# Where and when feed-forward weights are prepared: pieces spread over two attention stages, DVE's order changed in the first, and two moves between engines

## The diff under test

- Nine pieces stay in the first attention, in turns -1, 0, 2, 4, ... 14, and six go to the second, in turns 2, 4, ... 12, with buffers of their own; there the transposes use the two rotating PSUM banks of the projections, four squares at a time.
- In the first attention's turn DVE does the maxima and the subtraction (softmax_a) ahead of the piece's scales, and the residual and the norm's statistics ahead of the piece's rounding.
- The first attention's normalisation (a_xn) goes from DVE to ACT, with a shift that POOL works out.
- In the second attention PE transposes the values (turn_v) ahead of the last two parts of attend, with two buffers for them, and ACT keeps them earlier.
- In the product stage the up tiles that POOL scaled go to ACT.

The diff, cut to its core (the methods of BlockPieces are those of BlockWeights, renamed and counted from the first piece of the stage):

```diff
+class BlockPiecesInBanks(BlockPieces):
+
+
+
+    def banks(self, n):
+        return (self.squares(n) + 3) // 4
+
+    def banks_until(self, n):
+        return sum(self.banks(u) for u in range(n))
+
+    def steps_of(self, dve, n):
+        r, width = self.shape(n)
+        dve.wait_ge(self.step, n * self.STEPS + 4)
+
+        if n >= 2:
+            dve.wait_ge(self.turned, self.banks_until(n - 1))
+        self.nc.vector.tensor_tensor(self.blocks(self.rnd, n), self.blocks(self.nat, n),
+                                     self.over_blocks(self.inv[0:r, 0:width // self.BLK], n), ALU.mult).then_inc(self.nat_used, 1)
+
+    def keep_bank(self, act, n, j, place):
+        act.wait_ge(self.turned, self.banks_until(n) + j + 1)
+
+        if n >= 2:
+            act.wait_ge(self.low_kept, n - 1)
+        lo, hi = 4 * j, min(4 * j + 4, self.squares(n))
+        whole, m = self.whole[:, n % 2], self.first + n
         if m < IT:
+            ins = self.nc.scalar.copy(whole[:, lo:hi, 0:tile_rows(m)], place[:, 0:hi - lo, 0:tile_rows(m)])
+        elif hi < IT:
+            ins = self.nc.scalar.copy(whole[:, lo:hi, :], place[:, 0:hi - lo, :])
         else:
+            self.nc.scalar.copy(whole[:, lo:hi - 1, :], place[:, 0:hi - 1 - lo, :])
+            ins = self.nc.scalar.copy(whole[0:LAST, hi - 1, :], place[0:LAST, hi - 1 - lo, :])
         ins.then_inc(self.whole_kept, 1)
...
@@ -353,7 +412,7 @@
         oT = s.sb("oT", [P, 2, DC, P], F16)
         norm = Norm(nc, s)
 
-        blocks.work(s, full[:, :, :].rearrange("p c n -> p (c n)"))
+        blocks = BlockPieces(nc, s, weights, first_blocks, block_turns, full[:, :, :].rearrange("p c n -> p (c n)"))
 
 
         ps_r = s.ps("ps_r", [P, 2, DC, P])
@@ -421,7 +480,7 @@
 
 
         def prepared(t):
-            return t if 0 <= t < BlockWeights.TOTAL else None
+            return blocks.at(t)
 
         def split_piece(t):
             return prepared(t - 2)
@@ -453,8 +512,9 @@
                 blocks.load(sp, 1)
                 for turn in range(2, NT + 1):
                     load(turn)
-                    if 2 <= turn - 2 < BlockWeights.TOTAL:
-                        blocks.load(sp, turn - 2)
+                    for n in range(2, len(block_turns)):
+                        if turn == max(2, min(NT, block_turns[n - 2] + 4)):
+                            blocks.load(sp, n)
                     if turn > XR:
                         norm.store(sp, x_out, turn - XR - 1, turn - XR)
                 for turn in range(NT - XR + 1, NT + 1):
@@ -670,7 +730,10 @@
                         pairs(t + 2)
                     if real(t + 1):
                         exps(t + 1)
+                    if real(t - 1):
+                        norm.normed_on_scalar(act, t - 1)
                     if split_piece(t) is not None:
+                        act.wait_ge(blocks.whole_kept, split_piece(t) + 1)
                         blocks.high(act, split_piece(t))
 
             @block.vector
@@ -715,6 +778,8 @@
 
                 def residual(turn):
                     dve.wait_ge(proj_ready, turn)
+                    if turn > 1:
+                        dve.wait_ge(norm.xn_ready, turn - 1)
                     nc.vector.scalar_tensor_tensor(norm.y[:, :], bank("y", turn).rearrange("p c n -> p (c n)"), SPLIT ** -2,
                                                    xt[:, turn % XR, :], ALU.mult, ALU.add).then_inc(norm.y_ready, 1)
 
@@ -738,16 +803,16 @@
                         o_low(t - 1)
                     if real(t + 3) and t + 3 > 1:
                         x_low(t + 3)
+                    if real(t + 1):
+                        softmax_a(t + 1)
                     if prepared(t) is not None:
                         blocks.scales(dve, prepared(t))
                         blocks.steps_of(dve, prepared(t))
-                    if real(t + 1):
-                        softmax_a(t + 1)
+                    if real(t - 1):
+                        residual(t - 1)
+                        norm.moments(dve, t - 1)
                     if prepared(t) is not None:
                         blocks.rounded_steps(dve, prepared(t))
-                    if real(t - 1):
-                        residual(t - 1)
-                        norm.vector(dve, t - 1)
                     if real(t + 1):
                         softmax_b(t + 1)
                 norm.end(dve, NT)
@@ -781,10 +846,10 @@
                     if split_piece(t - 1) is not None:
                         blocks.low(pool, split_piece(t - 1))
                     if real(t - 1):
-                        norm.root(pool, t - 1, m_half)
+                        norm.root_and_shift(pool, t - 1, m_half)
                     if real(t + 1):
                         normalised(t + 1)
-                pool.wait_ge(blocks.low_kept, BlockWeights.TOTAL)
+                pool.wait_ge(blocks.low_kept, len(block_turns))
 
 
 class Quant:
...
@@ -832,7 +897,7 @@
         nc.gpsimd.partition_all_reduce(self.all[:, :], self.mine[:, :], P, RMAX).then_inc(self.step, 1)
...
@@ -857,7 +922,7 @@
         q = s.sb("q", [P, 2, NBLK, QH, W])
         kp = s.sb("kp", [P, 2, D + W])
         vp = s.sb("vp", [P, D + W])
-        vT = s.sb("vT", [P, 2, 4, P])
+        vT = s.sb("vT", [P, 2, 2, 4, P])
         dots = s.sb("dots", [P, 4, SLOTS, SPAN])
         pr = s.sb("pr", [P, 2, 4, SLOTS, SPAN])
         mx = s.sb("mx", [P, 4, SLOTS])
@@ -866,6 +931,7 @@
         pT = s.sb("pT", [P, 2, 4, 4, P])
         o = s.sb("o", [P, 4, 8, W])
         norm = Norm(nc, s)
+        blocks = BlockPiecesInBanks(nc, s, weights, first_blocks, block_turns)
 
         ps_s = s.ps("ps_s", [P, 4, SLOTS, SPAN])
         ps_o = s.ps("ps_o", [P, 2, 8, QH, W])
@@ -907,9 +973,17 @@
         def real(turn):
             return 1 <= turn <= NT
 
-        order = [(what, t + ahead) for t in TURNS for what, ahead in USES if real(t + ahead)]
+        def turned_piece(t):
+            return blocks.at(t - 2)
+
+        order = []
+        for t in TURNS:
+            order += [(what, t + ahead) for what, ahead in USES if real(t + ahead)]
+            if turned_piece(t) is not None:
+                order += [("block", blocks.banks_until(turned_piece(t)) + j) for j in range(blocks.banks(turned_piece(t)))]
         emptied = {"q": (q_ready, 1, 0), "k": (k_ready, 1, 0), "v": (v_ready, 1, 0),
-                   "va": (vT_ready, 2, -1), "vb": (vT_ready, 2, 0), "y": (norm.y_ready, 1, 0)}
+                   "va": (vT_ready, 2, -1), "vb": (vT_ready, 2, 0), "y": (norm.y_ready, 1, 0),
+                   "block": (blocks.whole_kept, 1, 1)}
 
         def bank(what, turn):
             return ps_w[:, order.index((what, turn)) % 2, :]
...
@@ -949,6 +1023,9 @@
                     if turn > CR:
                         sp.wait_ge(v_done, turn - CR)
                     sp.dma_start(ct[:, turn % CR, :], rows(ctx, turn - 1)).then_inc(ct_in[turn % CR], 16)
+                    for n in range(len(block_turns)):
+                        if n < 2 and turn == 3 or n >= 2 and turn == max(3, min(NT, block_turns[n - 2] + 4)):
+                            blocks.load(sp, n)
                     if turn > XR:
                         norm.store(sp, x_out, turn - XR - 1, turn - XR)
                 for turn in range(NT - XR + 1, NT + 1):
...
                                                start=True, stop=True, tile_position=(32 * i, 32 * r))
                     if half == 1:
                         mm.then_inc(o_done, 1)
@@ -1056,11 +1133,16 @@
                         attend(t - 1, 0, 1)
                     if real(t):
                         turn_probs(t)
+                    if real(t):
+                        turn_v(t)
                     if real(t - 1):
                         attend(t - 1, 1, 0)
                         attend(t - 1, 1, 1)
-                    if real(t):
-                        turn_v(t)
+                    if turned_piece(t) is not None:
+                        for j in range(blocks.banks(turned_piece(t))):
+                            use = blocks.banks_until(turned_piece(t)) + j
+                            wait_for_bank(pe, "block", use)
+                            blocks.turn(pe, turned_piece(t), bank("block", use).rearrange("p (c n) -> p c n", n=P), ident, 4 * j, 4 * j + 4)
 
             @block.scalar
...
@@ -1086,11 +1168,11 @@
                     nc.scalar.activation(vp[:, LEFT:LEFT + D], bank("v", turn), ACT.Identity, bias=bias[:, 2:3]).then_inc(v_ready, 1)
 
                 def keep_turned_v(turn):
-                    if turn > 1:
-                        act.wait_ge(o_done, 2 * (turn - 1))
+                    if turn > 2:
+                        act.wait_ge(o_done, 2 * (turn - 2))
                     for u, what in enumerate(("va", "vb")):
                         act.wait_ge(v_turned, 2 * (turn - 1) + u + 1)
-                        nc.scalar.copy(vT[:, u, :, :].rearrange("p c n -> p (c n)"), bank(what, turn)).then_inc(vT_ready, 1)
```

(82 more changed lines are left out.)

123 lines of the change are left out of this document (61 added, 62 removed).

## The program it belongs to

```python
def reference(x, ctx_4096, ...):
    x = _layernorm(x + _L0_attn_ref(x, L0_attn_Wq, L0_attn_Wk, L0_attn_Wv, L0_attn_Wo), axis=-1)
    x = _layernorm(x + _L0_xattn_ref(x, ctx_4096, L0_xattn_Wq, ...), axis=-1)
    x = _layernorm(x + _L0_ffn_ref(x, L0_ffn_w_gate, L0_ffn_w_up, L0_ffn_w_down), axis=-1)
    ...

def _L0_attn_ref(x, Wq, Wk, Wv, Wo):        # 32 heads of 16, 8 of keys and values, 64 rows a batch
    xq, xk = apply_rotary_emb(xq), apply_rotary_emb(xk)
    scores = jnp.einsum('bqhd,bkhd->bhqk', xq, xk) / math.sqrt(HEAD_DIM)
    scores = jnp.where(causal[None, None], scores, -jnp.inf)
    probs = jax.nn.softmax(scores.astype(jnp.float32), axis=-1)
    out = jnp.einsum('bhqk,bkhd->bqhd', probs, xv)
    return out.reshape(b, s, N_HEADS * HEAD_DIM) @ Wo

def _L0_xattn_ref(x, cond, Wq, bq, Wk, bk, Wv, bv, Wo, bo):    # 8 heads, a window of 16 keys
    dots = jnp.einsum('bhdt,bhdtw->bhtw', qh, k_win) * scale
    attn = jax.nn.softmax(dots, axis=-1)
    out = jnp.einsum('bhtw,bhdtw->bhdt', attn, v_win)
    return _pointwise(Wo, bo, out)

def _L0_ffn_ref(x, w_gate, w_up, w_down):   # w_gate, w_up 1376 x 512, w_down 512 x 1376
    def block_qdq_weight(w, block=32, bits=4):
        wb = w.reshape(out_f, in_f // block, block)
        scale = jnp.maximum(jnp.max(jnp.abs(wb), axis=-1, keepdims=True) / 7, 1e-12)
        return jnp.clip(jnp.round(wb / scale), -8, 7) * scale
    up = act_qdq(jnp.einsum('bsh,ih->bsi', xq, block_qdq_weight(w_up)))
    gate = act_qdq(jnp.einsum('bsh,ih->bsi', xq, block_qdq_weight(w_gate)))
    gate = act_qdq(gate * fixed_qdq(sigmoid(gate), 1 / 65536))
    return jnp.einsum('bsi,hi->bsh', act_qdq(gate * up), block_qdq_weight(w_down))
```

## Where the time went without the edit

| what | value |
|---|---|
| median of 3 runs | 1535.03 us |
| the profiled execution, its own time | 1535.1 us |
| its span, core 2, the slowest of 8 (1515.9 to 1533.3) | 1533.3 us |
| PE, DVE, ACT, POOL busy over the span | 74%, 69%, 44%, 25% |
| 0 to 416 us, first attention: PE, DVE, ACT, POOL busy | 291.7, 308.2, 166.2, 170.8 us |
| granted TensorE clock there | 0.78 |
| 489 to 739 us, second attention: PE, DVE, ACT, POOL busy | 220.0, 182.5, 140.4, 61.5 us |
| granted TensorE clock there | 0.94 |
| first residual of the 16 tiles, first and last start: first attention | 91.4, 416.0 us |
| the same, second attention | 489.6, 739.0 us |

### Profiler output for the unedited kernel

One profiled execution on the slowest core, in us unless ns is written; L12 is line 12 of the kernel. 1 busy time (PEld: TensorE's weight loads), 2 busy tenths in 40 slices (PEclk: granted clock), 3 DMA queues, 4 the chain that ended last, 5 costly groups with the idle time before them and its releaser, 6 DMA issues. The chain is left out here.

```text
span 1533.3 us, 34171 instructions; the slowest of 8 cores (1515.9 to 1533.3 us)
## 1 busy us (share of the span) xinstructions
PE 1136.2 (74%) x14792; PEld 693.3 (45%) x14792; DVE 1065.0 (69%) x1583; ACT 670.4 (44%) x1009; POOL 382.9 (25%) x259
## 2 busy tenths in 40 slices
PE   3578778777669998898399999930065989489957
PEld 1355555445337666666144444410033757133445
DVE  2788888887436877766667569969815898777723
ACT  2344344334326655654122268956404554134411
POOL 0345345354402222222000022219400011210210
PEclk9788777786658999998599999975567998758979
DMA  4111111100020111100210012234246465322000
GB/s 126 42 43 35 56 46 40 65 33 15 22 73 24 52 45 46 58 31 24 65 34 28 1 62 93 95 129 152 67 130 189 141 180 164 87 70 60 14 35 15
DMA packets 51154, 103.02 MB, mean 67 GB/s; under 512 B 7132, under 2 KB 10940, under 8 KB 49628
## 3 DMA queue, kind: packets, MB, share of 16 engines
q1 hardware_dynamic: 51004, 100.84, 21.0%
HBM read 78.54 MB, written 22.28 MB: 66 GB/s over the span
## 5 line engine op out<-in xcount | busy, mean ns | idle before, releaser
L1348 PE MATMUL f0g_ps_w<-f0g_xqT,f0w_wgu 128*128 128x512 f16 (+1 forms) x1056 | 235.1, 384 | 6.2 <-ACT f0g_up L1388 4.9
L1348 PEld LDWEIGHTS f0g_ps_w<-f0g_xqT,f0w_wgu 128*128 128x128 f16 (+1 forms) x1056 | 106.2, 101 | 130.9 <-ACT f0g_up L1388 7.7
L531 PE MATMUL a_ps_s<-a_ident,a_pr 128*128 128x128 f32 x256 | 55.1, 406 | 75.1 <-DVE a_sc L705 75.1
L1223 POOL TENSOR_TENSOR c_pr<-c_pr,c_rs 128x1024 f32<-128x1024 f32 x32 | 60.5, 1912 | 173.0 <-DVE c_rs L1164 173.0
L482 PE MATMUL a_ps_qkv<-a_w_all,a_xT 128*128 128x512 f16 (+1 forms) x384 | 81.7, 378 | 15.1 <-DVE a_xT L57 15.1
L1688 PE MATMUL f0d_ps_y<-f0w_wd,f0d_op 128*128 128x512 f16 (+1 forms) x66 | 17.3, 431 | 99.5 <-DVE f0d_op L1702 99.5
L531 PEld LDWEIGHTS a_ps_s<-a_ident,a_pr 128*128 128x128 f32 x256 | 49.9, 217 | 83.2 <-issue 83.1
L999 PEld LDWEIGHTS c_ps_s<-c_kp,c_q 32*64 32x64 f32 x4096 | 71.0, 144 | 23.0 <-issue 23.0
L999 PE MATMUL c_ps_s<-c_kp,c_q 32*64 32x32 f32 x4096 | 75.9, 228 | 5.3 <-issue 5.2
L1099 ACT ACTIVATE c_pr<-c_dots 128x1024 f32<-128x1024 f32 x32 | 33.8, 1057 | 104.8 <-DVE c_dots L1154 104.8
L634 ACT ACTIVATE a_pr<-a_sc 128x2048 f32<-128x2048 f32 x16 | 30.6, 1912 | 106.4 <-DVE a_sc L705 106.4
(11 more groups left out here) (334 smaller groups left out, 2823.7 us busy)
## 6 DMA issues: line engine op xcount, KB each, us to landing
up_scratch<-f0g_up SPq DMA_DIRECT2D x40, 256.0 KB, 2.1
f0p_up<-up_scratch SPq DMA_DIRECT2D x10, 1024.0 KB, 4.7
a_stage<-in_latent_q SPq DMA_DIRECT2D x8, 1024.0 KB, 9.5
a_stage<-in_latent_o SPq DMA_DIRECT2D x8, 1024.0 KB, 9.7
c_xt<-x_after SPq DMA_DIRECT2D x18, 256.0 KB, 3.3
c_ct<-in_ctx SPq DMA_DIRECT2D x18, 256.0 KB, 3.9
x_after<-c_xn SPq DMA_DIRECT2D x18, 256.0 KB, 2.5
a_xt<-in_x SPq DMA_DIRECT2D x16, 256.0 KB, 2.7
```

What stands on the lines that cost most here:

```text
L531: mm = pe.transpose(ps_s[:, j, a, :, :].rearrange("p e k -> p (e k)"), pr[:, turn % 2, h:h + 2, :].rearrange("p e k -> p (e k)"), ident[:, :])
L1223: nc.gpsimd.tensor_tensor(part, part, per_row(rs, g).unsqueeze(2).broadcast_to([P, 2 * SLOTS, SPAN]), ALU.mult).then_inc(probs_ready, 1)
L1348: mm = pe.matmul(ps_w[0:r, bank, :], wgu[:, a, m, c, it * P:it * P + r], xqT[:, b, c, bass.ds(g * D, D)], start=(c, a, b) == products[0], ...
```

## Expected

It took DVE to set the first attention's turn, with a PE loop as floor after the change. 1535 - 48 (first attention) + 12 (second attention, net) - 5 (product stage) = 1494 us, range 1470 to 1516.

## Measured

The kernel now needs 1.4% less time.

The changed kernel takes 1522.1 us (median of 5 runs) against 1535.03 us; two of the five were disturbed (a lower clock on one half of the chip), and over the others the ratio to the kernel before is 0.9864, with a 95% interval of 0.9815 to 0.9913: 1.4% faster, some 21 us.

A forecast was written before the change was run, and what follows sets the result against it.

The forecast's parts named there:

- forecast 48 us saved: First attention: DVE sets the turn; mean turn falls from 23.0 to 19.7 us, 3.3 us saved fifteen times, about 48 us.
- floor of 17.5 us for a turn: First attention: PE's 13.8 us from probability transposes to scores, plus about 4.6 us maxima and subtraction, allow no turn below 17.5 to 18.7.
- forecast to hold up the next copy by 2 us: First attention, piece's turn: ScalarE's norm waits for statistics behind the piece and delays the next copy of probabilities by 2 us.
- forecast 24 us more: Second attention: six pieces, each adding 4 us beyond DVE's free time, cost 24 us.
- DVE has 4.5 us free: Second attention: DVE is busy 12.2 of a turn's 16.7 us, so 4.5 us can absorb part of a piece's 7 us.
- forecast 12 us less: Second attention: the value transposes moved earlier fill part of PE's idle time and save 12 us.
- PE's 30 idle us: Second attention: PE is busy 14.7 us of each 16.7 us turn; the 30 us idle over fifteen turns counted as fillable.
- forecast 5 us less: Product stage: seven of POOL's passes go to ScalarE, which had 33 us free, saving 5 us.
- strongest way to a slower kernel: Second-attention pieces cost 9 us six times, 54 us; first attention gains only 15 us; about 1574 us; any slowdown 0.04.

## Review

### Why the prediction was right in direction and twice too large

**The main cause.** The change spreads the preparation of the weights, 15 pieces, over two attention stages. Its gain is the six pieces taken out of the first attention, 62 us, and two thirds of it are lost again in the second attention, 43 us, by the same pieces and by the new place of the transposes of the attention values. With all 15 pieces put back into the first attention, and all else of the change kept, that stage took 326.4 us, as before the change (323.7), against 264 us with nine pieces; the whole kernel was then 1.4% slower than before. So the spreading is worth some 43 us of the whole time, and all the rest of the change together costs some 22 us. The second attention grew from 247.4 to 290.4 us. The kernel came out at 0.9864 of the time before, about 21 us faster, where 41 us (1494 us) were forecast. By this ratio it takes 1514 us, at the upper end of the forecast range of 1470 to 1516; the median of its five runs, 1522.1 us, lies outside.

**First attention, forecast 48 us saved, measured 54 us (60 on the cores at a clock of 0.88 and above).** The size was near by luck, as the parts of the sum were off and made up for each other. It took 23.0 us for each of fifteen turns and 19.7 us after the change, a stage of some 295 us; on core 2 the turns were 21.6 us long on average before (the last three 15.1, 14.9 and 12.2 us), and 17.6 us after. A piece's DVE passes ahead of the maxima cost 5.9 us before; behind them they cost 3.0 us, as two small scale steps no longer run beside POOL (1.40 and 1.78 us became 0.18 and 0.12). The Trainium skill says in "SBUF — State Buffer", section "SBUF: two separate sides", that VectorE and GpSimd share one pair of ports, which the instruction that starts first holds to its end while the other blocks, where VectorE's instruction is of a form that takes this pair. The trace agrees with it: the steps of 1.40 and 1.78 us ended within 0.05 us of POOL's pass beside them, and a third such step took 2.40 us beside a POOL pass and 0.19 us with POOL idle. The forecast's floor of 17.5 us for a turn was too high: it took PE's transposes at 3.65 us, the length at the lower clock. PE's waits ahead of these transposes fell from 64.9 to 10.6 us over the stage of core 2, it was granted a clock of 0.88 instead of 0.75, the same transposes took 1.94 us, and a turn without a piece 15.2 us.

**The norm on ScalarE, forecast to hold up the next copy by 2 us in a piece's turn, measured 5.2 us.** The mechanism was right and mis-sized. PE waited 41.2 us in 8 waits for that copy over the stage, 2.0 us before the change. In 11 turns ScalarE's wait ended with the norm's shift from POOL (28.0 us), which follows the statistics; in 4 turns it ended with a store (21.7 us), which was not foreseen: the norm waits until the previous tile is stored, and SyncE issues that store behind the load of the next piece, which waits for DVE. With all 15 pieces in this stage, issuing the store first took 12 us off it. Put back on DVE, in a kernel with nine pieces there, the norm made the stage 7 us shorter (264 to 256.9).

**Second attention, the pieces: forecast 24 us more, measured 36 us alone.** The failed step is "DVE has 4.5 us free" in a turn. That idle time was real, but most of it is one wait, of 2.65 us in a turn, inside the loop that sets the turn: DVE's subtraction and residual, PE's projections and attend behind them, ScalarE's first heads, DVE again. Work put at the turn's end comes ahead of the subtraction and does not shorten this wait: on core 2 it was 37.8 us over the stage before, 41.2 us in the changed kernel, and 41.4 us with the transposes of the values put back. Only the smaller wait, for PE's scores, shrank (13.8 to 8.5 us). A part of the cost goes with the clock: PE idled 4.34 us behind the piece and then ran at 1.2 GHz, and its probability transposes went from 1.97 to 3.67 us. How the 36 us divide between the two is not shown. DVE's passes moved to where DVE waits and POOL is idle took the wait for ScalarE down to 16.7 us and gave 24 of the 43 us back, with the same work on PE and ScalarE. The rounding alone moved there gave nothing back: the wait for ScalarE fell to 30.3 us, and the one for PE's scores grew to 28.1 us. Why PE's scores came so late there stays open.

**Second attention, the value transposes: forecast 12 us less, measured 25 us more where no piece stands beside them, 6.5 us more with the pieces (one profiled execution each).** This step failed by its sign. It counted PE's 30 idle us in the stage as time to be filled. Moved up, the transposes left PE less busy at the turn's end (1.67, 1.34 and 1.64 us in three stretches of 2 us); the granted clock fell from 1.00 to 0.50 there and the next two projections took 3.88 us for 2.14. Over the stage these projections and the scores kept PE busy for 28 us more, and DVE waited 27 us more for scores. With the transposes and their copies back and no piece in the stage it took 247.8 us again, at a clock of 0.96. "TensorE: Matmul & The Clock Gate" in the Trainium skill, Part 1, has the array's clock halved or restored by how busy the array has been; the three stretches and the fall to 0.50 behind them agree.

**Product stage, forecast 5 us less, measured 5.2 us less** for product and down together: POOL's busy time fell from 56.7 to 26.9 us, DVE's multiply from a median of 3.68 to 2.28 us, and ScalarE became the busiest engine there with 63.8 us. No run undid this move alone; in all seven kernels with it the stretch took 98.0 to 99.6 us.

**Not in the forecast.** The first residual came 8.6 us earlier. It came at 80.9 us also with all pieces in the first attention, and with the norm back on DVE, so neither the spreading nor the norm's move alone brought it. The stretch between the attentions grew by 3.7 us; with no piece in the second attention and all else kept it was 72.6 us for 75.4, so most of that growth is the first piece there. By the median of the cores the kernel gained 25 us; the slowest core, which the metric takes, gained 13 us in the profiled execution, as core 0 took 419.5 us behind the feed-forward where the others took at most 405.9, in a part that the change does not touch. The forecast had no term for such a difference between cores.

The forecast had named as its strongest way to a slower kernel that each piece goes whole into its turn of the second attention while the first attention gains little. The larger part of it happened nearly as told: 54 us more in the second attention was its price, and 43 us came. It did not decide, because the first attention gave back 54 to 60 us and not 15.

### What to carry to other kernels

Idle time of an engine inside the loop that sets a turn is not free: before work is put into such a turn, follow the wait back, and if it leads to the engine's own earlier instruction, the work belongs in that wait and not in front of that instruction. When an instruction moves earlier or to another engine, look up every semaphore it waits for, stores too, and what stands ahead of the one that releases it in the DMA queue's order. And price PE's instructions at both clock levels: a reorder that thins PE's work for a few microseconds can cost more than the wait it fills.

### What the runs showed of the hardware

- Moving eight transposes of 0.13 us each, and their two copies, to an earlier place in a turn, with no work added, lengthened a stage from 247.8 to 273.1 us; the granted clock of that stage went from 0.96 to 0.83 on core 2, in a kernel that has no other difference there. In the 8 us before the clock fell, in the turn that was read, PE was never idle for more than 0.95 us at a time.
- A VectorE step over 128 x 43 elements took 0.19 us with GpSimd idle and 2.40 us beside a GpSimd pass; one over 128 x 32 took 0.12 and 1.78 us, and ended 0.04 us after GpSimd's pass.
- It goes the other way too: GpSimd's step over a single column (the root of the norm) took 0.55 us in turns without a piece and 1.29 us beside VectorE's two rounding passes, and ended 0.04 us after the second of them.
- The same instructions in the first attention ran at a granted clock of 0.88 to 0.90 on four cores and 0.80 to 0.82 on the other four in one execution (264 and 274 us), while three other kernels with the same first attention had 262 to 266 us on all eight.
